# The last chunk's routing as one unbroken run, with the shared MLP behind it and its gated values counted by halves

**Profile.** How to read it: one execution, slowest core, us unless ns; L and a number is a source line. 1 busy time by engine, 2 the same in 40 slices (tenths; PEclk the granted TensorE clock), 3 DMA queues, 4 the chain that set the end, 5 groups by cost and what they waited for, 6 DMA issues and landing times. The chain is left out here.

```text
span 1261.8 us, 16288 instructions
## 1 busy us (share of the span) xinstructions
PE 1094.0 (87%) x4826; PEld 716.7 (57%) x4826; DVE 754.9 (60%) x2088; ACT 579.7 (46%) x973; POOL 314.1 (25%) x317
## 2 busy tenths in 40 slices
PE   5639999999999999999999989769888778868772
PEld 4414665576566656665765566545555445456661
DVE  2355677657766785777577682748787766322221
ACT  2335436634653564356435634545656532034441
POOL 5130100100110011001120110223005673437775
PEclk9879999999999999999999999988989778989996
DMA  3120101130111121012350000269522225159997
GB/s 99 53 90 1 47 6 67 67 113 14 46 71 66 34 92 47 36 35 67 113 206 1 17 1 0 62 145 155 102 52 86 76 86 178 52 148 190 180 229 139
DMA packets 58453, 103.06 MB, mean 82 GB/s; under 512 B 10858, under 2 KB 38214, under 8 KB 58123
## 3 DMA queue, kind: packets, MB, share of 16 engines
q1 hardware_dynamic: 39227, 59.29, 17.6%
q0 software_dynamic: 19152, 42.92, 13.3%
HBM read 58.59 MB, written 53.00 MB: 88 GB/s over the span
## 5 line engine op out<-in xcount | busy, mean ns | idle before, releaser
L693 PE MATMUL b_ring<-left 128*128 128x256 f32 x960 | 212.1, 379 | 0.0
L683 PE MATMUL b_ring<-right,left 128*128 128x512 f32 x480 | 208.4, 592 | 0.0
L693 PEld LDWEIGHTS b_ring<-left 128*128 128x128 f32 x960 | 181.5, 190 | 25.5 <-issue 1.4
L1175 POOL TENSOR_TENSOR b_rstd<-b_veps,b_mhalf 128x4 f32<-128x4 f32 x32 | 37.9, 1185 | 595.6 <-DVE b_veps L1241 595.6
L683 PE MATMUL b_ring<-XT,b_wqkv 128*128 128x512 f32 x384 | 171.8, 598 | 6.9 <-DMA b_wqkv<-in_wqkv 6.9
L683 PEld LDWEIGHTS b_ring<-right,left 128*128 128x128 f32 x480 | 91.1, 190 | 114.9 <-issue 103.1
L683 PEld LDWEIGHTS b_ring<-XT,b_wqkv 128*128 128x128 f32 x384 | 72.4, 192 | 86.2 <-issue 78.1
L945 ACT ACTIVATE left<-b_ring,b_cur 128x512 f32<-128x512 f32 x128 | 88.0, 687 | 64.2 <-PE b_ring L683 44.3
L1351 DVE RECIPROCAL b_mixing<-b_mixing 128x1024 f32<-128x1024 f32 x16 | 104.8, 6553 | 0.6
L1801 POOL DMA_INDIRECT xe<-m_row,m_idx x84 | 82.9, 987 | 46.2 <-issue 27.9
L2116 ACT ACTIVATE a_ET<-a_pB 128x512 f32<-128x512 f32 x128 | 74.2, 595 | 42.1 <-PE a_pB L1866 40.9
(11 more groups left out here) (339 smaller groups left out, 1854.5 us busy)
## 6 DMA issues: line engine op xcount, KB each, us to landing
xe<-b_nil POOLq DMA_DIRECT2D x16, 1284.0 KB, 6.5
x_rows<-xe SPq DMA_DIRECT2D x32, 321.0 KB, 4.0
left<-in_w SPq DMA_DIRECT2D x8, 1024.0 KB, 6.1
x_wt<-in_wexp SPq DMA_DIRECT2D x16, 384.0 KB, 4.5
b_wqkv<-in_wqkv SPq DMA_DIRECT2D x4, 768.0 KB, 4.5
b_rows<-in_rows SPq DMA_DIRECT2D x8, 384.0 KB, 5.2
right<-qparts SPq DMA_DIRECT2D x16, 192.0 KB, 4.9
left<-qparts SPq DMA_DIRECT2D x16, 192.0 KB, 5.2
```

The costliest lines, as they stand in the source:

```text
L683: last = pe.matmul(bank[:, :], lhsT(k), rhs(k), start=(k == 0), stop=(k == n_k - 1))
L693: last = pe.matmul(bank[:, j * D:(j + 1) * D], src[:, k, tile], weights[:, k, :], start=(k == 0), stop=(k == n_k - 1))
L1175: pool.tensor_tensor(rstd[:, :], veps[:, :], mhalf[:, :], ALU.pow).then_inc(s_rs, 1)
```

**Old kernel.**

| what | value |
|---|---|
| runs | 1265.44, 1270.20, 1269.73 us, median 1269.73 |
| profiled execution | 1263.46 us, its span 1261.8 us |
| TensorE, VectorE, ScalarE, GpSimd busy in the span | 87%, 60%, 46%, 25% |
| last addition of the attention to `h` starts | 1041.29 us |
| first shared up on TensorE starts | 1041.09 us |
| TensorE clock 1060.0 to 1066.8, 1085.7 to 1089.0, 1100.4 to 1104.2 us | 1.00, 0.55, 1.00 of full |
| first half of the matmuls of down 2 (1085.72), of down 3 (1100.46) | 3.42, 1.99 us |
| first instruction of the experts' stage on the chain that ended last | 1109.27 us |

**Computes.**

```python
def _route(x_flat, gate_weight, e_bias):
    scores = jax.nn.sigmoid(x_flat @ gate_weight.T)
    sfc = scores + e_bias[None, :]
    group_scores = jax.lax.top_k(sfc.reshape(T, NG, E // NG), 2)[0].sum(-1)
    _, gidx = jax.lax.top_k(group_scores, TG)
    ...
    _, topk_idx = jax.lax.top_k(tmp, K)            # K = 8 of E = 64
    topk_w = jnp.take_along_axis(scores, topk_idx, axis=1)
    return topk_idx, topk_w / (topk_w.sum(-1, keepdims=True) + 1e-20) * SCALE
...
h = jax.nn.silu(jnp.einsum('ech,efh->ecf', xe, w1)) * jnp.einsum('ech,efh->ecf', xe, w3)
ye = jnp.einsum('ecf,ehf->ech', h, w2)
out = jax.ops.segment_sum(vals * flat_w[:, None], flat_t, num_segments=T)
shared = jax.nn.silu(x @ shared_gate.T) * (x @ shared_up.T) @ shared_down.T
return out + shared
```

**Patch.** TensorE, ScalarE and VectorE run all steps of chunk 3's routing without a part of the shared MLP between them, but for up 0 and its sigmoids, which stay ahead. VectorE gates chunk 0 after the routing. Up, down and the gated values of neighbouring chunks are interleaved by halves, and the semaphore of the gated values counts halves (`s_hd`), which is what the next up, the next sigmoid and the down wait for.

```diff
--- before.py
+++ after.py
@@ -1972,23 +1972,22 @@
                     pe.wait_ge(s_es, 1)
                     pe.matmul(pG[:, 3 * P:3 * P + EARLY], expert[:, 0, :], sel[:, 0:EARLY], start=True, stop=True).then_inc(s_el, 1)
 
-            def shared_up(l):
+            def shared_up(l, f):
                 if l:
-                    pe.wait_ge(s_hd, l)
-                else:
+                    pe.wait_ge(s_hd, KS * (l - 1) + f + 1)
+                elif f == 0:
                     pe.wait_ge(s_sw, 48)
                     pe.wait_ge(s_m, (SEQS - 1) * HEADS)
                     pe.wait_ge(s_e, SEQS * HEADS + 1)
                     pe.wait_ge(s_e, SEQS * HEADS + 2)
-                for f in range(KS):
-                    for i, wt in enumerate((sgate, sup)):
-                        for k in range(KD):
-                            last = pe.matmul(pS[2 * f + i], wt[:, k, f * P:(f + 1) * P], xT[:, k, l * CH:(l + 1) * CH],
-                                             start=(k == 0), stop=(k == KD - 1))
-                    last.then_inc(s_a, 1)
+                for i, wt in enumerate((sgate, sup)):
+                    for k in range(KD):
+                        last = pe.matmul(pS[2 * f + i], wt[:, k, f * P:(f + 1) * P], xT[:, k, l * CH:(l + 1) * CH],
+                                         start=(k == 0), stop=(k == KD - 1))
+                last.then_inc(s_a, 1)
 
             def shared_down(l):
-                pe.wait_ge(s_hd, l + 1)
+                pe.wait_ge(s_hd, KS * (l + 1))
                 if l:
                     pe.wait_ge(s_hs, l)
                 else:
@@ -2028,19 +2027,20 @@
             quad_transposed(SEQS - 1, QUADS - 1)
             y_transposed(SEQS - 1)
             project(SEQS - 1)
-            shared_up(0)
+            for f in range(KS):
+                shared_up(0, f)
             for o in range(14):
                 routed(ROUTED, o)
+            for o in range(14, SPAN):
+                routed(ROUTED, o)
+            shared_up(1, 0)
             shared_down(0)
-            shared_up(1)
-            for o in range(14, 27):
-                routed(ROUTED, o)
-            shared_down(1)
-            for o in range(27, SPAN):
-                routed(ROUTED, o)
+            shared_up(1, 1)
             for l in range(2, NC):
-                shared_up(l)
-                shared_down(l)
+                shared_up(l, 0)
+                shared_down(l - 1)
+                shared_up(l, 1)
+            shared_down(NC - 1)
 
         @block.scalar
         def _(act):
@@ -2097,9 +2097,9 @@
                     scored(l)
 
             def shared_gated(l):
-                if l:
-                    act.wait_ge(s_hd, l)
                 for f in range(KS):
+                    if l:
+                        act.wait_ge(s_hd, KS * (l - 1) + f + 1)
                     act.wait_ge(s_a, KS * l + f + 1)
                     act.activation(sg[:, f, :], pS[2 * f], ACT.Sigmoid).then_inc(s_sg, 1)
 
@@ -2299,16 +2299,12 @@
                     dve.wait_ge(s_el, 1)
                     dve.tensor_copy(early[:, :], pG[0:1, 3 * P:3 * P + EARLY]).then_inc(s_et, 1)
 
-            def shared_hidden(l):
-                for f in range(KS):
-                    dve.wait_ge(s_sg, KS * l + f + 1)
-                    last = dve.tensor_tensor(sgg[:, f, :], sg[:, f, :], pS[2 * f], ALU.mult)
-                link(last)
-                if l:
+            def shared_hidden(l, f):
+                dve.wait_ge(s_sg, KS * l + f + 1)
+                link(dve.tensor_tensor(sgg[:, f, :], sg[:, f, :], pS[2 * f], ALU.mult))
+                if l and f == 0:
                     dve.wait_ge(s_d, l)
-                for f in range(KS):
-                    last = dve.tensor_tensor(hid[:, f, :], sgg[:, f, :], pS[2 * f + 1], ALU.mult)
-                last.then_inc(s_hd, 1)
+                dve.tensor_tensor(hid[:, f, :], sgg[:, f, :], pS[2 * f + 1], ALU.mult).then_inc(s_hd, 1)
 
             def shared_added(l):
                 dve.wait_ge(s_d, l + 1)
@@ -2338,21 +2334,17 @@
             divide(SEQS - 1, QUADS - 1)
             add(SEQS - 1)
             routed(ROUTED, 0)
-            shared_hidden(0)
-            for o in range(14, 25):
-                routed(ROUTED, o)
-            shared_added(0)
-            for o in range(25, 27):
-                routed(ROUTED, o)
-            shared_hidden(1)
-            for o in range(27, SPAN):
+            for o in range(14, SPAN):
                 routed(ROUTED, o)
             dve.wait_ge(s_kc, NC)
             link(dve.tensor_reduce(kall[:, NT:NT + 1], kall[:, 0:NT], AX.X, ALU.add))
             dve.tensor_copy(g["kwait"][:, :], kall[:, NT:NT + 1]).then_inc(s_kw, 1)
-            for l in range(2, NC):
+            for f in range(KS):
+                shared_hidden(0, f)
+            for l in range(1, NC):
+                shared_hidden(l, 0)
                 shared_added(l - 1)
-                shared_hidden(l)
+                shared_hidden(l, 1)
             shared_added(NC - 1)
             dve.wait_ge(s_hs, NC)
```

**Effect.** The edit cost 0.70% of the run time.

The kernel after takes 1275.89 us in the median of 8 runs (1272.48 to 1282.26), against 1266.40 of the kernel before in the same comparison (1263.12 to 1270.20). The ratio is 1.0070 with a 95% interval of 1.0047 to 1.0093, which on 1266.40 us is 6.0 to 11.8 us. The change made the kernel slower.

What follows compares the result with a forecast made beforehand. Shared MLP bounds the stage: from 1072.4, matmuls 31.0 plus clock 1.7 reach 1105.1; wait 2.73, down 3.7, addition 1.3 give 1112.8 against 1105.5, 7.3 later. Predicted whole time 1276.5 us, range 1271 to 1281.

Steps and rivals of the forecast that it cites:

- the sooner start: TensorE's remaining matmuls start near 1072.4 us, once chunk 0's first half is gated, 3.5 us earlier than before.
- the last wait: TensorE's wait before the last down-projection, claimed to remain at 2.73 us.
- the stage ends with the shared MLP and not with the scatters: Shared MLP's last VectorE addition ends the stage; scatters have some ten microseconds to spare. Opposite case: 1264.5 us.
- off the path: VectorE's routing ends about 6.4 us sooner, scatters about 5 us sooner, without setting the stage's end.
- The sum: TensorE's three ups and four downs, clock loss, last wait, last down and addition end at 1112.8 us, 7.3 later.
- the clock is a small part: TensorE starts at the lower clock after idling, adding about 1.7 us to its matmuls behind the routing.

**Why the prediction was right.**

**The main cause.** The kernel is 0.70% slower (0.47 to 0.93%, 6.0 to 11.8 us) because 13.7 us of shared-MLP matmuls, which TensorE did before while VectorE routed the last chunk, are now done after the routing, on the chain that ends the stage. They are one up (the gate and up projections of a chunk of tokens) of 6.9 us and two downs (the down projection) of 3.4. This is shown by taking the change apart, each time over one stretch, from the start of the attention's last addition to the first instruction of the experts' stage. The stretch was 67.99 us before and 74.63 after. With the unbroken order alone it was 84.90 (the whole kernel 1.28% slower than before); with the interleaving by halves alone, all 13.7 us again under the routing, 64.74 (0.24% faster); with only chunk 0's gating and down, and chunk 1's up, put back under the routing of the kernel after, 67.94 (0.09% faster, interval on both sides of 1). So the order costs 16.9 us, and the halves win 10.3 of them back. In the rows the 6.64 us add up so: 13.7 more of matmuls, 3.7 less for the sooner start behind the routing (30.88 us into the stretch against 34.59), 2.9 less for the wait between up 2 and down 2 that is gone (2.73 by the trace's own count of idle time), 0.5 less in the last wait. The lower clock is nearly even: 1.6 us were lost at the start of up 1, and 1.5 at down 2 before.

**That the stage ends with the shared MLP and not with the scatters: right.** After the change the last scatter ends 5.9 us sooner in the stretch (54.69 before, 48.79 after), and GpSimd idles 25.83 us in front of the next stage, 13.29 before. With the halves alone the last scatter ended at 54.84, as before, and the stage ended 3.25 us sooner all the same. From the end of the shared MLP's last addition to the next stage it was 3.76 to 3.78 us in the profiles of all six kernels.

**That the routing becomes about 6.4 us shorter and that this is off the path: right for the scatters.** The count of taken slots, near the routing's end, comes 6.55 us sooner (from 34.86 to 28.31 us after the attention's last addition). With chunk 0's down and chunk 1's up put back it stayed nearly as early, 29.09, and the stretch was what it had been before the change. By another way the routing is on the path after the change: chunk 0 is gated behind it, and TensorE's first up behind the routing waits 2.69 us for that gating. The forecast had this in its sum as the sooner start.

The Trainium skill says in "Perfetto Trace Analysis", section "Optimization Strategy", that where the most contended engine changes over time, "performance may be improved by interleaving those regimes in addition to optimizing within each regime." This case's runs agree from both sides: to part VectorE's routing from TensorE's matmuls alone cost 16.9 us in the stretch, and after the change TensorE idles 9.50 and 3.69 us within the routing and 2.69 us behind it.

**The sum.** It was said that three ups and four downs would start 31.1 us after the attention's addition (measured 30.88), run without waits at the pace of the rows before (measured: no wait from the start of up 1 to the end of up 3), lose 1.7 us to the lower clock at the start (measured 5.22 against 3.60 us recorded, 1.62), and end 7.3 us later than before (measured 6.65). The term that was somewhat off is the last wait: the 2.73 us before the last down were carried over, and they became 2.19, because the first half of its hidden columns is gated already while the second half of up 3 runs. The last down itself was put at 3.7 us, which is full clock, and it ran so. That was luck: its first half came 1.6 us slower in three of the six kernels, and the forecast then would have missed by 0.9 us on the other side. The rest of the 0.65 us lies in the start, 0.2 us sooner than forecast, with rounding in the terms.

**The whole time.** 1276.5 us was forecast and 1275.89 measured. The closeness owes something to chance. The forecast stood on a median of 1269.73 for the kernel before (plus 7.3 that is 1277.0, and 0.5 less was set without a reason given), which over 8 runs was 1266.40; the difference of the medians is thus 9.5 us, of which the stretch explains 6.64. The experts' stage took 1.0 us more in the profile after, and in the four others it took 152.3 to 153.1 us, on both sides of the 152.5 us before. The attention's end varied by 8 us in six profiles of the same instructions. With filling matmuls on TensorE, told of in the next paragraph, the stretch was 6.8 us longer than before and the whole time 7.5, so that there 0.7 remained. Whether the 2.9 us are more than this variation is open; the interval of the timed runs, 6.0 to 11.8 us, holds 6.64 as well as 9.5.

**That the clock is a small part: right in size, but its place moves.** When TensorE was kept busy within the routing with matmuls that nobody reads, the clock at the start of up 1 was 1.00 and 1.52 us came back there. At the last down, after a wait of 2.19 us as in the kernel after, the clock then was 0.53 and not 1.00, 1.61 us were lost, and the stretch was 74.81. The Trainium skill says in "TensorE: Matmul & The Clock Gate", Part 1, that the default state is throttled, that activity releases it, and that how many matmuls run at the lower clock when a kernel starts varies from run to run of the same kernel. The trace agrees with the first: the clock stood at 0.50 while TensorE idled 9.50 us within the routing after the change, and came to 1.00 in the run of matmuls behind it. For the second no kernel was profiled twice here.

**What to carry to other kernels.**

When two chains share a stage, find which one ends it before making either one unbroken. Here the interleaved work made VectorE's routing 6.5 us longer, on a chain that had some ten to spare (GpSimd idled 13.29 us behind the last scatter), and paid for itself by covering 13.7 us of TensorE's work on the chain that had none. Signalling a result by halves pays by the waits it removes (2.7 us each here) and by the lower clock that can follow a wait (1.4 to 1.7 us on the next group here), where the consumer has other work to put into them.

**What the runs showed of the hardware.**

The first half of the last down, which follows a wait of TensorE, took 1.99 us at a clock of 1.00 in the kernels before, after and with the order alone (waits 2.73, 2.19, 2.73 us). It took 3.60 to 3.67 us at 0.52 to 0.53 with the halves alone, with chunk 0's down and chunk 1's up put back, and with the filling matmuls (waits 2.19 us). The length of the wait does not decide it. One trace can show both: before the change the first half of down 2 took 3.42 us (0.55) and that of down 3 1.99 (1.00), each after an up of the same matmuls and a wait of 2.73 us. With the order alone the first halves of the downs of chunks 1, 2 and 3 took 3.47, 1.99 and 1.99 us, again each after a wait of 2.73 us. A kernel can thus gain or lose 1.6 us at such a place without any difference in TensorE's work or wait just ahead of it. In the three kernels with the slow last down the stretch came out 0.7, 1.4 and 0.8 us above the range that had been expected for it. What decides it stays open, as does whether the same place in the same kernel shows both in repeated profiles.
